# A vision tower on eight cores: ten heads of lead, one pair's tokens through TensorE, and steps of the first slots moved up

**Profile.** The page is one execution under the profiler, slowest core; times in us unless marked ns, Lnnn a source line. Parts: engine busy times, 40 slices in busy tenths (PEclk is TensorE's granted clock), DMA queues, the critical chain, the costliest instruction groups (busy, mean ns, idle before and its releaser), DMA issues.

```text
span 173.0 us, 3127 instructions; the slowest of 8 cores (167.2 to 173.0 us)
## 1 busy us (share of the span) xinstructions
PE 131.4 (76%) x1120; PEld 86.4 (50%) x1120; DVE 102.9 (59%) x287; ACT 78.7 (45%) x174; POOL 27.5 (16%) x44
## 2 busy tenths in 40 slices
PE   0001998795899879067998987999997986999982
PEld 0001885673555535044555644656654554667871
DVE  1877998867427350262276667575646665316884
ACT  2000401343424894122555858556866745652180
POOL 5000004000000269542000002430000520100200
PEclk9999999999558999955799999999999999999999
DMA  4997040000000000500000000000000000000006
GB/s 140 250 277 273 0 97 24 0 0 5 1 0 1 4 3 0 101 21 5 0 1 2 5 5 0 1 1 4 1 3 4 1 5 1 0 0 4 0 2 242
DMA packets 4046, 6.40 MB, mean 37 GB/s; under 512 B 512, under 2 KB 2624, under 8 KB 3904
## 3 DMA queue, kind: packets, MB, share of 16 engines
q1 hardware_dynamic: 3488, 5.95, 12.0%
q10 hardware_dynamic: 544, 0.26, 0.7%
HBM read 4.05 MB, written 1.05 MB: 29 GB/s over the span
## 4 chain that ended last, share of the span: by engine, by line
PE 59%; DVE 13%; DMA 9%; issue 7%; ACT 6%; POOL 3%; SPq 1%; DVEq 0%; POOLq 0%
PE ps_s L974 19%; PE ps_o L1016 9%; DMA gw<-gate_w 6%; DVE negm L745 5%; PE ps_b L917 5%; DMA h<-img 4%; PE ps_m L955 2%; PE ps_c L938 2%; PE ps_a L910 2%; PE ps_m L1184 2%; ACT qx L411 2%; PE ps_a L923 2%; PE ps_c L917 2%; PE ps_a L931 2%; DVE prob L596 2%
## 5 line engine op out<-in xcount | busy, mean ns | idle before, releaser
L745 DVE TENSOR_REDUCE negm<-ps_m 128x2 f32<-128x512 f32 x60 | 38.7, 687 | 40.8 <-PE ps_m L955 38.5
L503 ACT ACTIVATE prob<-ps_s 128x512 f32<-128x512 f32 x60 | 32.5, 593 | 30.1 <-PE ps_s L974 29.2
L974 PE MATMUL ps_s<-qx,kx 32*128 32x256 f32 x240 | 37.9, 436 | 9.6 <-DVE negm L745 5.7
L955 PE MATMUL ps_m<-kp,qx 32*128 32x256 f32 x240 | 37.9, 437 | 1.1 <-ACT qx L411 1.1
L974 PEld LDWEIGHTS ps_s<-qx,kx 32*128 32x128 f32 x240 | 23.5, 203 | 19.0 <-issue 17.8
L955 PEld LDWEIGHTS ps_m<-kp,qx 32*128 32x128 f32 x240 | 22.7, 203 | 1.5 <-issue 1.0
L1016 PE MATMUL ps_o<-prob,vaug 128*32 128x256 f32 x256 | 18.0, 400 | 0.0
L917 PE MATMUL ps_b<-xnT,w_attn 128*128 128x256 f32 x44 | 13.9, 445 | 0.0
L1038 PE MATMUL ps_s<-w_attn,ident 128*128 128x256 f32 x40 | 11.7, 461 | 2.3 <-DVE gate L626 2.3
L1034 PE MATMUL ps_o<-gpart,blk 128*128 128x10 f32 x4 | 1.2, 368 | 14.4 <-DVE gpart L596 14.4
L1038 PEld LDWEIGHTS ps_s<-w_attn,ident 128*128 128x128 f32 x40 | 9.3, 239 | 4.1 <-issue 2.4
(11 more groups left out here) (168 smaller groups left out, 208.7 us busy)
## 6 DMA issues: line engine op xcount, KB each, us to landing
gw<-gate_w SPq DMA_DIRECT2D x1, 1152.0 KB, 9.9
img<-x SPq DMA_DIRECT2D x2, 512.0 KB, 7.5
out<-prob SPq DMA_DIRECT2D x4, 256.0 KB, 2.1
h<-img SPq DMA_DIRECT2D x6, 128.0 KB, 2.8
w_attn<-attn_w SPq DMA_DIRECT2D x1, 512.0 KB, 12.1
w_ffn<-ffn_w SPq DMA_DIRECT2D x1, 512.0 KB, 12.3
w_rows<-rows SPq DMA_DIRECT2D x1, 384.0 KB, 13.0
gw<-gate_w SPq DMA_DIRECT2D x1, 368.0 KB, 6.7
```

Source lines behind the costliest of these rows:

```text
L503: act.activation(flat(prob[:, h % 8]), score_bank(H * i + h)[:], ACT.Exp, scale=SCALE).then_inc(exp_ok, 1)
L745: dve.tensor_reduce(negm[:, i % 2, half, :, n % HC], scores, AX.X, ALU.max, negate=True).then_inc(max_ok, 1)
L955: done = pe.matmul(piece_bank(g)[:, c * T:(c + 1) * T], qx[rows, i, half, odd, c * P:(c + 1) * P], kp[rows, i, half], start=True, stop=True)
L974: done = pe.matmul(score_bank(n)[:, c * T:(c + 1) * T], kx[rows, i, half, odd, c * P:(c + 1) * P], qx[rows, i, half, odd], start=True, sto ...
```

**Timings so far.**

| | before |
|---|---|
| time, median of 3 runs | 174.79 us (174.59 to 175.0) |
| profiled execution | 175.04 us, span 173.0 us on the slowest core (core 3), 167.2 us on the shortest (core 5) |
| mean granted TensorE clock | core 3 0.941, core 7 0.950, the others 0.967 to 0.979 |
| busy on core 3 | TensorE 131.4 us (76%), VectorE 102.9 (59%), ScalarE 78.7 (45%), GpSimd 27.5 (16%) |

**Task.**

```python
cur, details = img, []
for _ in range(3):
    cur, h, v, d = _dwt2(cur)              # Haar, each step scaled by 1/sqrt(2)
    details.append((h, v, d))
rec = cur * sigmoid(cur.reshape(B, -1) @ Wa + ba)[:, :, None]
for (h, v, d), (Wd, bd) in zip(reversed(details), det_params):
    w = softmax(stack([h, v, d], axis=1).reshape(B, -1) @ Wd + bd)
    rec = _idwt2(rec, h * w[:, 0], v * w[:, 1], d * w[:, 2])
h = rec                                     # 256 tokens of 256
x = layernorm(h); k = v = x @ Wk; q = x @ Wq    # 16 heads of 16
h = h + softmax(q k^T * 256**-0.5) v @ Wo + bo
x = layernorm(h) * ln_gamma + ln_beta
w_q = clip(round(weight / (mean(|weight|) + EPS)), -1, 1)
gamma = max(|x|)
y = clip(x * 128 / gamma, -128 + EPS, 128 - EPS) @ w_q * (gamma * beta / 128)
out = h + y
```

**Modification.** LEAD goes from 8 to 10 heads, and two further heads' maxima are taken in the ramp; heads are worked in plain order, without the former exchange of pairs (`pieced`). Image 0's tokens no longer go through a DMA: `tokens_by_rows` multiplies the rows of `img` by 0/1 matrices (`spread`) into two PSUM banks, from which VectorE takes statistics and normalises, and ScalarE copies them to `h1`. The last step of that inverse transform is done in two parts with a semaphore count each. The second pair's forward transform goes to GpSimd, around the reciprocal square root of image 0. Image 1 is normalised at the end of the ramp and transposed in slot 0. The second pair's gate logits, values and scalings move up, the statistics of images 2 and 3 down, and projections, keys, token transposes and the output projection of the neighbouring images change places in the slots. The filler products have other counts and places. One of the first `feed_forward` halves moves behind the last slot.

```diff
 QUADS = H // 4
 FOURS = H * (NI - 1) + 8
 LAST_ORDER = (2, 0, 3, 1)
-WARM = (9, 8, 2)
-WARM_SLOT = {0: 1, 8: 1, 10: 2, 12: 1}
+WARM = (7, 0, 7)
+WARM_RAMP = (1, 1, 4, 1)
+WARM_SLOT = {0: 2, 6: 3, 10: 3, 12: 1, 14: 3}
 
 
...
-            return (g // 2 ^ 1) * 2 + g % 2
-
         def piece_bank(g):
-            return [ps_m[0], ps_m[1], ps_c, ps_s[0]][g % 4] if g < LEAD else ps_m[g % 2]
+            return [ps_m[0], ps_m[1], ps_c, ps_s[0]][g % 4] if g < 8 else ps_m[g % 2]
 
         def score_bank(n):
...
+        tokens_0 = [ps[:, 0:T].rearrange("p (c e) -> p c e", c=QC) for ps in (ps_c, ps_s[1])]
...
 
-            for i in range(GI):
-                tokens_in(0, i)
+            tokens_in(0, 1)
...
             def ramp():
-                for i in range(GI):
-                    rstd(i)
+                pool.wait_ge(x_in[1], 16)
+                pool.wait_ge(rec_part, 2)
+                cur, half, even, odd, bands = haar_views(1, 0)
+                pool.tensor_tensor(half[:, 0], cur[:, :, 0], cur[:, :, 1], ALU.add)
+                seq.link(pool.tensor_tensor(half[:, 1], cur[:, :, 0], cur[:, :, 1], ALU.subtract))
+                rstd(0)
+                pool.tensor_tensor(bands[:, 0::2], even, odd, ALU.add)
+                seq.link(pool.tensor_tensor(bands[:, 1::2], even, odd, ALU.subtract))
+                seq.link(forward(pool, seq, 1, 1))
+                forward(pool, seq, 1, 2).then_inc(fwd_done, 1)
+                rstd(1)
...
                     gate_scale(0, l)
-                act.wait_ge(rec_ok, 1)
-                for i in range(GI):
-                    token_block_in(act, 0, i, 1)
+                act.wait_ge(rec_part, 2)
+                token_block_in(act, 0, 1, 1)
+                act.wait_ge(xn_ok, 1)
+                for b in range(CB):
+                    last = copy(h1[:, 0, :, b * CW:(b + 1) * CW], tokens_0[b])
+                last.then_inc(tok_ok, 1)
                 evac_xnT(0, ps_a)
                 queries(0, 0, ps_b)
-                evac_xnT(1, ps_s[1])
                 queries(0, 1, ps_b)
...
-                    if h == 3:
                         if t.s == 0:
                             gate_exp(1)
+                        if t.s <= 1:
+                            evac_xnT(i + 1, ps_c)
+                    if h == 3:
                         max_row(i, 2, ps_c)
-                    if h == 5:
-                        evac_oT(i, 0)
-                        if t.has(1):
-                            queries(i + 1, 0, ps_c)
                         if t.s == 0:
                             gate_scale(1, 2)
+                        if t.has(1):
+                            queries(i + 1, 0, ps_a)
+                    if h == 5:
+                        if t.s == 0:
+                            gate_scale(1, 1)
+                        evac_oT(i, 0)
+                        if t.s == 0:
+                            gate_scale(1, 0)
+                        if t.has(1) and t.has(-1):
+                            keys(i + 1, 0)
                     if h == 7:
                         max_row(i, 3, ps_c)
                         if t.s == 0:
-                            gate_scale(1, 1)
-                        if t.has(1):
                             keys(i + 1, 0)
...
                             evac_oT(i, 1)
-                        if t.s == 0:
-                            gate_scale(1, 0)
-                        if t.has(1) and t.has(-1):
-                            evac_attT(i - 1)
+                            queries(i + 1, 1, ps_b)
...
+            last.then_inc(made_dve, 1)
 
...
-                variance1(0)
+                cur, half, even, odd, bands = haar_views(0, 0)
+                n = RB * CW // 4
+                for part in (slice(0, n), slice(n, 2 * n)):
+                    dve.tensor_tensor(cur[:, part, 0], half[:, 0, part], half[:, 1, part], ALU.add)
+                    last = dve.tensor_tensor(cur[:, part, 1], half[:, 0, part], half[:, 1, part], ALU.subtract)
+                    last.then_inc(rec_part, 1)
+                dve.wait_ge(rec_part, 2)
+
+                variance1_first()
+                normalised1_first()
                 variance1(1)
-                normalised1(0)
-                normalised1(1)
-                link(forward(dve, seq, 1, 2))
+                plain(0, 0, ps_a)
+                dve.wait_ge(fwd_done, 1)
                 dve.wait_ge(gprod, 1)
-                for n in (9, 6, 7, 8, 3, 4, 5):
+                for n in (9, 6, 7, 8, 3, 4, 5, 0):
                     gate_product(1, n)
-                plain(0, 0, ps_a)
-                gate_product(1, 0)
-                gate_product(1, 1)
                 for g in range(4):
                     piece(g)
                 plain(0, 1, ps_a)
-                for g in range(4, LEAD):
+                gate_product(1, 1)
+                for g in range(4, 8):
                     piece(g)
                 gate_product(1, 2, last=True)
+                for g in range(8, LEAD):
+                    piece(g)
+                normalised1(1)
+                gate_logits(1)
 
...
 
+            def variance1_first():
+                dve.wait_ge(tok_ps, 1)
+                for b in range(CB):
+                    for c in range(QC):
+                        last = dve.bn_stats(bn0[:, c, b], tokens_0[b][:, c])
+                link(last)
+                for c in range(QC):
+                    last = dve.bn_aggr(mv1[:, 0, c], bn0[:, c])
+                last.then_inc(var1_ok, 1)
+
+            def normalised1_first():
+                dve.wait_ge(rstd1_ok, 1)
+                for b in range(CB):
+                    for c in range(QC):
+                        last = dve.tensor_scalar(xn[:, 0, c, b * CW:(b + 1) * CW], tokens_0[b][:, c], mv1[:, 0, c, 0:1],
+                                                 rstd1[:, 0, c:c + 1], ALU.subtract, ALU.mult)
+                last.then_inc(xn_ok, 1)
...
                         if t.s == 0:
-                            gate_logits(1)
+                            gate_values(1)
+                        if t.s == 1:
+                            variance1(3)
                         if t.has(-2):
                             normalised2(i - 2)
                     if h == 3:
                         if t.has(1):
                             plain(i + 1, 0, ps_b)
-                        if t.s == 0:
-                            gate_values(1)
-                        if t.has(-1):
-                            normalise(i - 1, 0, ps_a)
-                    if h == 5:
+                        else:
...
+                        normalise(i - 1, 0, ps_b)
                     if h == 9:
                         if t.s == 0:
                             weight_mean()
-                        if t.s == 1:
-                            ternary_rounded()
-                        if t.has(-2):
-                            size2(i - 2)
+                        if t.has(1) and t.has(-1):
+                            normalise(i - 1, 1, ps_a)
                     if h == 11:
-                        if t.s == 0:
-                            variance1(2)
                         if t.s == 1:
                             ternary_copies()
                     if h == 13:
                         if t.s == 0:
-                            variance1(3)
+                            variance1(2)
...
+                        pe.wait_ge(rec_part, r // 2 + 1)
+                    for b in range(CB):
+                        rows = slice(b * rows_per, (b + 1) * rows_per)
+                        last = pe.matmul((ps_c, ps_s[1])[b][:, 0:T], spread[rows, r], img[0][rows, r * T:(r + 1) * T],
+                                         start=(r == 0), stop=(r == RB // QC - 1))
+                last.then_inc(tok_ps, 1)
 
             def ramp():
                 gate_sums(0)
                 pe.wait_ge(attn_w_in, 16)
                 pe.wait_ge(gate_ok, 1)
                 wake(WARM[0])
-                pe.wait_ge(rec_ok, 1)
                 wake(WARM[1])
-                pe.wait_ge(var1_ok, 1)
+                tokens_by_rows()
                 wake(WARM[2])
                 pe.wait_ge(xn_ok, 1)
...
                 project(0, 0, 1, ps_b)
-                pe.wait_ge(xn_ok, 2)
-                transposes(ps_s[1], xn[:, 1]).then_inc(xnT_ps, 1)
-                first_pieces(0)
+                pe.wait_ge(tok_ok, 1)
+                first_pieces(0, 4)
...
                 pe.wait_ge(qx_ok, 1)
                 project(0, 1, 1, ps_b)
-                wake(1, ps_o)
-                pe.wait_ge(xnT_ok, 2)
+                wake(WARM_RAMP[1], ps_o)
                 maxima_rows(0, 0, ps_s[1])
-                first_pieces(4)
-                wake(1, ps_o)
+                first_pieces(4, 8)
+                wake(WARM_RAMP[2], ps_o)
+                first_pieces(8, LEAD)
                 pe.wait_ge(mT_ok, 1)
+                wake(WARM_RAMP[3], ps_s[1], T)
                 maxima_rows(0, 1, ps_s[1])
```

(131 more changed lines are left out.)

51 lines of the change are left out of this document (21 added, 30 removed).

**Predicted.** The prediction took the serial ramp before the first scores and slot 0's TensorE stall on the slowest core as what the change acts on: 174.8 - 0.5 - 5.7 - 3.5 - 1.5 + 1 = 164.6 us, range 160 to 169 us.

**Outcome.** The edit saved 11.0% of the run time.

The changed kernel takes 155.09 us (median of 4 runs, 154.36 to 155.64) against 174.69 us before: a ratio of 0.8902, 95% interval 0.8828 to 0.8975. That is 19.6 us less. 164.6 us were forecast with a range down to 160 us, so the direction was right and the size about half of the measured one. The profiled execution took 155.64 us; the cores' spans are 150.7 to 152.8 us. In each of the six runs of the changed kernel with the lead alone back at eight, one die took over 1% longer than the other at a lower clock, so its 229.3 us show only the order of size.

A forecast was written before the change was run, and what follows sets the result against it.

The forecast's parts named there:

- The stall of slot 0: Slot 0, slowest core: TensorE's 5.7 us wait for a maximum, behind a late token DMA, should go completely.
- the low clock behind it: Slowest core, clock 0.54 at 75 to 85 us, right behind the idle stretch: expected gone, -3.5 us.
- The lead and the moved steps: Later slots: moved queries and keys, fewer last-burst pieces, -1.5 us; ramp: two more maxima, part of 1.2 us given back.
- Queries and keys moved up and fewer pieces in the last bursts: Later slots and last bursts: queries and keys earlier, fewer pieces, -1.5 us.
- two more maxima in the ramp: Before slot 0: with the second pair's later gate products, they give back 1.2 us of the ramp's gain.
- The first drop of the clock: Slowest core, granted clock 0.58 at 45 to 55 us: named, but no gain was forecast from it.
- The ramp: Before the first scores: 1.7 us gained on image 0's token path, 1.2 us given back, net -0.5 us.
- replacing a 3.63 us DMA by products: Ramp, image 0's tokens: eight TensorE products instead, 1.4 us remaining; gain 1.7 us after 0.5 us more for statistics and normalisation.
- statistics and normalisation in four instructions: Ramp, image 0: four instructions instead of two, costing 0.5 us more.
- The fillers: Slot 0: more filler products, costing +1 us.

**Why the prediction was right about the direction and wrong about the size.**

**The main causes.** There are two. First, worth 7 to 8.4 of the 19.6 us, the second pair's gates come earlier, so its tokens arrive before the statistics want them: with these gate steps alone moved up, the kernel before falls from 175.5 to 167.1 us, and with them alone put back, the changed kernel rises from 155.1 to 163.0 us. Second, and most of the other 11 us, the lead of ten heads together with the order of steps that it allows: with the lead alone back at eight (and the products on separate rows of the array), the changed kernel takes 173.7 us with 14 waits of TensorE for row maxima, 21.7 us in all, which it doesn't have at ten. How the share of the order of steps divides among its single moves was not measured.

**The stall of slot 0, about right.** The forecast was that an idle stretch of 5.7 us, caused by a late token DMA, and the low clock behind it, 3.5 us, would go, 9.2 us together; moving the gate steps up in the kernel before gave 8.4 us, and putting them back in the changed kernel cost 8.0 us (7.7 and 7.1 us by the ratios to the kernel before of the same session). With the gates put back, the stretch (4.4 us) and a low clock between 71 and 78 us are there on every core. The Trainium skill ("TensorE: Matmul & The Clock Gate", section "What's actually happening") states that the low clock is the default and that activity releases it; the traces agree for this drop, as the half clock of the kernel before begins on core 3 at 74.0 us, in that idle stretch. The first drop of the same core begins at 43.2 us, with TensorE in a burst.

**The lead and the moved steps, mis-sized.** This is the step that failed. Queries and keys moved up and fewer pieces in the last bursts were put at 1.5 us, and the lead of ten figured only as a cost, two more maxima in the ramp; with 1 us for fillers, the slots were to gain 0.5 us beside the stall. Measured on cores whose clock stayed full, the four slots, from the first exponential to the last, took 96.9 us with the gates alone moved up, 92.6 us with the queries moved up and the lead of ten as well, and 87.2 us in the changed kernel: 9.7 us less, not 0.5. The trace of before showed a part of it: TensorE waited 7.0 us in 9 pieces in front of the transposes of maxima (on core 5), because the last two of the four heads were in the burst just before:

```profile
PE ps_c L938 <- DVE negm L745: 7.0, 9, 1.5
```

The forecast counted only the one long wait and not the many short ones.

**The first drop of the clock, put at nothing.** The prediction named two stretches at a low clock on the slowest core, at 45 to 55 and at 75 to 85 us, and took only the second off. The first went as well, and it had cost about 2.6 us: in one execution of the kernel before, slots 0 and 1 took 64.5 us on core 3, which had both, and 61.9 us on core 0, which had only the second. With the gate steps alone moved up, a drop of 3.4 or 6.8 us at that place was there on six of eight cores; with queries and lead changed too, on none.

On the slowest core the sum then closes: 8.6 us for the stall and the second drop (61.9 us against 53.3 us for slots 0 and 1 with the gates moved up, at full clock), 2.6 us for the first drop and 9.7 us for the slots at full clock, less 0.7 us in the ramp, are 20.2 us, and its span fell from 173.0 to 152.8 us. This sum takes its terms from cores of different runs and so is an estimate.

**Neither half works alone.** Queries moved up alone made the kernel slower (177.9 us against 175.5): they had covered waits for maxima, which rose from 7.0 to 10.1 us, and each core got another 3.4 us at the low clock; which of the two counted for more is open. The new order of steps with a lead of eight takes 173.7 us although its clock stays full; the lead of ten in the old order leaves slots 1 and 2 at 25.2 and 25.6 us against 23.8 and 23.4 us. The new order puts the transposes of maxima right behind a burst, and with ten heads of lead the maxima that they need come from the burst before that one.

**The ramp, wrong.** 1.7 us were forecast from replacing a 3.63 us DMA by products, and 0.5 us net for the whole ramp. There is no clear net gain: the first exponential stands at 43.4 to 45.6 us over the cores after and at 43.6 to 45.9 us before, and on the slowest core it came 0.7 us later. Of the product path the terms were short. On core 3 the last rows are ready at 22.35 us, and the products end at 25.4 us, 3 us later instead of the forecast 1.4 us, because TensorE was in filler products until 23.4 us; and statistics and normalisation in four instructions each took 0.90 and 1.38 us where two took 0.76 and 0.75 us. From the last rows to the transposes of the tokens it takes 5.7 to 7.0 us over the cores, against 6.6 to 6.9 us before.

**The fillers.** They were priced at 1 us. In slot 0 of the changed kernel they fill 5.4 us of TensorE (0.86, 1.30, 1.30, 0.63 and 1.30 us on core 3) with 24 instructions where there were 10, and the slot is as long as slots 1 and 2. The first drop of the clock, at 42 to 53 us, went without the new ones: in the kernel before with gates, queries and lead of the change, but the old fillers, every core's clock is 0.997 or more. Whether the changed kernel needs its fillers wasn't tried, nor were the products for tokens or the forward transform on GpSimd taken out alone; they are within the 5.1 us by which that kernel (160.2 us) is slower than the changed one.

**What to carry to other kernels.**

Count the short, repeated waits of the bottleneck engine beside the long one: nine waits of 0.8 us add up to 7.0 us, more than the one of 5.7 us. A clock drop that only some cores have can be priced by comparing cores of one execution. How far a producer runs ahead and the order of the steps between the bursts are one choice, to be changed together; moving a step away can uncover a wait that it covered. When interleaved small products use parts of the array, check after every shift of the interleave that they still use different parts.

**What the runs showed of the hardware.**

With the 32-row products of scores and of maxima on different rows, four instructions, two of each group, started every 0.22 us; on the same rows four instructions of one group took 0.43 us and then four of the other. So a whole burst went from about 1.1 to about 2 us. The Trainium skill ("TensorE: Matmul & The Clock Gate", section "Why this matters for your kernels") states that small products run concurrently when each lies in a row group of its own; the traces agree and show the other side too.

With the shared rows the clock fell as well, on all eight cores, although TensorE waited 1.5 us at the longest in the 30 us before it on core 5. In the changed kernel with the lead alone at eight, core 5, before the clock fell at 98.0 us and over a longer stretch:

```profile
68.00:98.00 30.00, 24.58 (x200) 16.98 (x200) 13.43 (x31) 14.61 (x31) 3.08 (x5) 1.00 0.05 11
85.00:133.00 48.00, 42.05 (x256) 27.78 (x256) 18.46 (x44) 18.15 (x39) 4.36 (x7) 0.72 0.00 1
```

and the same work as in the second line on separate rows, core 0 of the changed kernel with the lead at eight and the pairs exchanged:

```profile
74.00:103.00 29.00, 22.73 (x256) 14.81 (x252) 17.83 (x43) 17.60 (x38) 3.42 (x4) 1.00 0.01 2
```

TensorE was busy 24.58 of 30 us (82%) before the clock fell in the first kernel, and 22.73 of 29 us (78%) in the second, whose clock stayed at 1.00, with waits for maxima of about the same size (1.5 and 1.7 us at most). The 88% of the stretch with the mean clock of 0.72 can't be set beside these, as products last longer at the low clock. The busy share alone doesn't tell which clock is granted. That the shared rows are what made the clock fall is not shown, and as the six runs of the first kernel spread from 225.5 to 248.8 us, how much of its time the low clock took is not settled.
